# A causal mask added by VectorE, a new layout for the stored values, and two diagonal tiles weighed in one block

## The edit

In the causal layer the mask of the row maxima leaves TensorE: VectorE's `tensor_tensor_reduce` adds a bf16 mask `tri` to the scores of one head and takes the maximum, one instruction for each head where one instruction took up to four heads. For the scores with keys on partitions, the diagonal 128 columns of all four heads become a piece of their own, and two matmuls, ahead of the four score matmuls, write the mask for all heads. In a causal half, the second diagonal tile is no longer weighed before the fourth tile's scores are begun but after them, together with the third. In both layers the values are stored in DRAM in the layout of their SBUF tile, one DMA for each half of a batch, not four, and a group's values are loaded by two DMAs, not one. The rows of ones of the second k tile are issued after the loads of groups 2 and 3, and TensorE waits for them at group 2.

```diff
-        p.v_scr = [nc.dram_tensor(f"v_scr{n}", (GROUPS, S, GH * VW), F32, kind="Internal").ap() for n in range(2)]
+        p.v_scr = [nc.dram_tensor(f"v_scr{n}", (B * HALVES, P, CT * H * VW), F32, kind="Internal").ap() for n in range(2)]
...
 def load_v(p, sp, layer, g):
-    s = g % VSETS
-    sp.dma_start(p.va[s][:].rearrange("p t h c -> p t (h c)"),
-                 p.v_scr[layer][g, :, :].rearrange("(t p) c -> p t c", p=P)).then_inc(p.v_in[layer][s], 16)
+    s, (b, hg) = g % VSETS, divmod(g, NG)
+    for h in range(HALVES):
+        sp.dma_start(p.va[s][:, h * CT:(h + 1) * CT, :, :].rearrange("p t h c -> p t (h c)"),
+                     p.v_scr[layer][b * HALVES + h].rearrange("p (t n) -> p t n", t=CT)[:, :, hg * GH * VW:(hg + 1) * GH * VW]).then_inc(p.v_in[layer][s], 16)
 
 def store_v(sp, scr, b, h, vout, stored):
-    for hg in range(NG):
-        sp.dma_start(scr[bass.ds(b * NG + hg, 1), h * CH:(h + 1) * CH, :].rearrange("o (t p) c -> p (o t) c", p=P),
-                     vout[:, :, hg * GH:(hg + 1) * GH, :].rearrange("p t h c -> p t (h c)")).then_inc(stored, 16)
+    sp.dma_start(scr[bass.ds(b * HALVES + h, 1), :, :].rearrange("o p n -> p (o n)"), vout[:].rearrange("p t h c -> p (t h c)")).then_inc(stored, 16)
...
+        tri = sb("tri", [P, S], BF16) if causal else None
...
         def pieces_of(kt, c):
-            n = heads_a_bank(CH - first_q(kt, c))
-            return [(kt, h, n) for h in range(0, GH, n)]
+            lo = first_q(kt, c)
+            out = []
+            if causal and c * CH + lo == kt * P:
+                out.append((kt, 0, GH, lo, lo + P))
+                lo += P
+            if lo < CH:
+                n = heads_a_bank(CH - lo)
+                out += [(kt, h, n, lo, CH) for h in range(0, GH, n)]
+            return out
...
-                set_ones(p, sp, ks[1], ones_in)
                 for g in range(2, SLOTS):
                     load_qk(p, sp, layer, g, qs[g // 2], ks[g // 2])
+                set_ones(p, sp, ks[1], ones_in)
...
+                if causal:
+                    nc.gpsimd.memset(tri[:], 0.0).then_inc(tri_made, 1)
+                    pool.wait_ge(tri_made, 1)
+                    nc.gpsimd.affine_select(out=tri[:, S - P:S], in_=tri[:, S - P:S], compare_op=ALU.is_ge, fill=MASKED, base=0,
+                                            pattern=[[-1, P]], channel_multiplier=1).then_inc(tri_made, 1)
...
                     dve.wait_ge(ring_full, number + 1)
+                    if causal:
+                        for i in range(heads):
+                            at = place_of(i, width)
+                            scores = ps[:].rearrange("p b c -> p (b c)")[:, at:at + width]
+                            last = nc.vector.tensor_tensor_reduce(scores, scores, tri[:, S - width:S], 1.0, LOWEST, ALU.add, ALU.max, out[:, i:i + 1])
+                        last.then_inc(ring_free, 1)
+                        return
...
-                def mask(ps, base, form, last):
-                    for half in range(2):
-                        cols = slice(half * HALF, P) if form == 0 else slice(0, (half + 1) * HALF)
-                        rows = slice(base, base + HALF)
-                        last = nc.tensor.matmul(ps[:, cols], p.pick[rows, half, :], p.masks[form][rows, half, cols], start=False, stop=half == 1)
-                    return last
+                def mask(ps, base):
+                    for half in (1, 0):
+                        cols, rows = slice(0, (half + 1) * HALF), slice(base, base + HALF)
+                        nc.tensor.matmul(ps[:, :, cols], p.pick[rows, half, :], p.mask[rows, half, cols].unsqueeze(1).broadcast_to([HALF, GH, (half + 1) * HALF]),
+                                         start=half == 1, stop=False)
...
-                            diagonal = causal and hi == width
-                            last = nc.tensor.matmul(ps[:, bank, at:at + hi - lo], q[rows, qt // CT, h + i, qt % CT * P:(qt % CT + 1) * P], k[rows, h + i, lo:hi],
-                                                    start=True, stop=not diagonal)
-                            if diagonal:
-                                last = mask(ps[:, bank, at + hi - lo - P:at + hi - lo], base, 0, last)
+                            at = lo if width > CH else place_of(i, width)
+                            last = nc.tensor.matmul(ps[:, at // CH, at % CH:at % CH + hi - lo], q[rows, qt // CT, h + i, qt % CT * P:(qt % CT + 1) * P], k[rows, h + i, lo:hi],
+                                                    start=True, stop=True)
...
                     for piece in pieces_of(kt, c):
-                        _, h, heads = piece
-                        n = piece_number[g, c, piece]
+                        _, h, heads, lo, hi = piece
+                        n, width = piece_number[g, c, piece], hi - lo
+                        diagonal = causal and c * CH + lo == kt * P
+                        if diagonal:
+                            yield 3 * CH // 2
+                            if n >= SB:
+                                pe.wait_ge(exp_done, n - SB + 1)
+                            mask(s_ps[n % SB][:].rearrange("p (n w) -> p n w", n=heads), base)
...
-                            diagonal = causal and c * CH + lo == kt * P
                             ps = s_ps[n % SB][:, i * width:(i + 1) * width]
-                            last = nc.tensor.matmul(ps, k[rows, h + i, kt * P:(kt + 1) * P], q[rows, c, h + i, lo:CH],
-                                                    start=True, stop=not diagonal)
-                            if diagonal:
-                                last = mask(ps[:, 0:P], base, 1, last)
+                            last = nc.tensor.matmul(ps, k[rows, h + i, kt * P:(kt + 1) * P], q[rows, c, h + i, lo:hi],
+                                                    start=not diagonal, stop=not diagonal or i == heads - 1)
                         last.then_inc(s_full, 1)
...
                         side_by_side(keys_by_queries(g, c, kt), ring_work(g + 1, (g, c), here))
-                        if before:
-                            weigh(*before)
-                        before = (g, c, kt)
+                        if not (causal and first_q(kt, c) == CH // 2):
+                            for step in before:
+                                weigh(*step)
+                            before = []
+                        before.append((g, c, kt))
```

More of the change, by code:

```diff
@@ L63 @@
 MOD_SCALE = 0.1
-MASKED = -1e30
+MASKED, LOWEST = -1e30, -3e38
 class Program:
@@ L93, in build @@
         p.ident = p.sb("ident", [P, P])
-        p.ident_bf = p.sb("ident_bf", [P, P], BF16)
-        p.causal = p.sb("causal", [P, 2, P], BF16)
         p.pick = p.sb("pick", [P, 2, P], BF16)
-        p.masks = [p.sb(f"mask{n}", [P, 2, P], BF16) for n in range(2)]
+        p.mask = p.sb("mask", [P, 2, P], BF16)
         p.ones = p.sb("ones", [2, P])
@@ L109, in build @@
         p.waits_apart = p.sem("waits_apart")
-        constants(p)
-        project_rope(p)
+        with ExitStack() as early:
+            p.ident_bf = p.sb("ident_bf", [P, P], BF16, early)
+            p.causal = p.sb("causal", [P, P], BF16, early)
+            constants(p)
+            project_rope(p)
         with ExitStack() as lasting:
@@ L154, in _ @@
                                         pattern=[[-1, P]], channel_multiplier=1).then_inc(shaped, 1)
[L155 to L158, removed]
+            nc.gpsimd.affine_select(out=p.causal[:], in_=p.causal[:], compare_op=ALU.is_ge, fill=MASKED, base=0,
+                                    pattern=[[1, P]], channel_multiplier=-1).then_inc(shaped, 1)
+            pool.wait_ge(shaped, 3)
             set_ones(p, pool, p.ks[0], p.ones_in)
@@ L163, in _ @@
                     pool.dma_start(p.pick[to, half, :], p.ident_bf[of, :]).then_inc(p.masks_in, 16)
-                    for form in range(2):
-                        pool.dma_start(p.masks[form][to, half, :], p.causal[of, form, :]).then_inc(p.masks_in, 16)
+                    pool.dma_start(p.mask[to, half, :], p.causal[of, :]).then_inc(p.masks_in, 16)
 def set_ones(p, eng, k, done):
@@ L280, in _ @@
                 for h in range(HALVES):
-                    sp.sem_inc(vout_free[h], 16 * NG)
+                    sp.sem_inc(vout_free[h], 16)
                 sp.wait_ge(w_in, 16 * len(NAMES))
@@ L301, in _ @@
                 for h in range(HALVES):
-                    sp.wait_ge(vout_free[h], 16 * NG * 2)
+                    sp.wait_ge(vout_free[h], 16 * 2)
                 for h in range(HALVES):
@@ L309, in _ @@
                 for h in range(HALVES):
-                    wait_apart(p, sp, vout_free[h], 16 * NG * (B + 1))
+                    wait_apart(p, sp, vout_free[h], 16 * (B + 1))
             @block.gpsimd
@@ L332, in _ @@
                 steps(pool, step)
+                pool.wait_ge(p.masks_in, 16 * 8)
             @block.scalar
@@ L414, in step @@
                     dve.wait_ge(v_done, chunk(b, h) + 1)
```

(41 more changed lines are left out.)

8 lines of the change are left out of this document (1 added, 7 removed).

## The computation

```python
def _L0_attn_ref(x, q_w, k_w, v_w, q_b, k_b, v_b, out_w, out_b):
    q, k, v = ...                      # projections with bias, 16 heads; q and k turned by RoPE
    attn = jnp.einsum('bqhd,bkhd->bhqk', q, k) * scaling
    probs = jax.nn.softmax(attn, axis=-1)
    out = jnp.einsum('bhqk,bkhd->bqhd', probs, v)
    return out.transpose(0, 2, 1, 3).reshape(B, S, D) @ out_w.T + out_b

def _attention(x, Wq, Wk, Wv, Wo):     # inside _L0_ffn_ref; its output feeds mod below
    q, k, v = ...
    scores = jnp.einsum('bqhd,bkhd->bhqk', q, k) / np.sqrt(HD)
    causal = jnp.tril(jnp.ones((s, s), bool))
    scores = jnp.where(causal, scores, jnp.finfo(scores.dtype).min)
    probs = jax.nn.softmax(scores, axis=-1)
    out = jnp.einsum('bhqk,bkhd->bqhd', probs, v).reshape(b, s, d)
    return out @ Wo.T
    ...
x = x + _layernorm(_L0_attn_ref(_layernorm(x, axis=-1), ...), axis=-1)
x = x + _layernorm(_L0_ffn_ref(_layernorm(x, axis=-1), ...), axis=-1)
```

## Where the time went without the edit

| what | value |
|---|---|
| time, median of 3 runs | 2185.58 us (2185.11 to 2192.06) |
| the profiled execution's own time | 2186.6 us |
| its span in the trace | 2184.8 us |
| granted TensorE clock, mean over the span | 0.913 |
| busy PE / PE weight loads / DVE / ACT / POOL | 1889.8 / 1075.2 / 1366.5 / 1083.7 / 291.4 us |
| first and last store of a finished half of attention 1 (32 halves) | issued at 1260.6 and 1841.8 us |
| DMA packets | 204,921, of them 78,520 under 512 B and 164,360 under 2 KB |

### Profiler output for the unedited kernel

One profiled execution on the slowest core, in us unless ns is written; L12 is line 12 of the kernel. 1 busy time (PEld: TensorE's weight loads), 2 busy tenths in 40 slices (PEclk: granted clock), 3 DMA queues, 4 the chain that ended last, 5 costly groups with the idle time before them and its releaser, 6 DMA issues. The chain is left out here.

```text
span 2184.8 us, 32454 instructions
## 1 busy us (share of the span) xinstructions
PE 1889.8 (86%) x12440; PEld 1075.2 (49%) x12440; DVE 1366.5 (63%) x1848; ACT 1083.7 (50%) x2034; POOL 291.4 (13%) x256
## 2 busy tenths in 40 slices
PE   4892888888888888896982999999999998999998
PEld 4771333333333333334551555555555553788887
DVE  4873888888888888833771566766666660333333
ACT  1120377777777777773331155555555553333432
POOL 4332000000000000001110460000000000343442
PEclk9995699999999999997996589997889895999999
DMA  5579033345333342001889545473453301111210
GB/s 187 182 189 176 14 47 45 45 63 81 50 47 45 45 61 40 16 9 47 256 242 226 86 76 71 63 106 48 57 76 53 52 17 46 35 43 38 77 39 20
DMA packets 204921, 170.28 MB, mean 78 GB/s; under 512 B 78520, under 2 KB 164360, under 8 KB 204792
## 3 DMA queue, kind: packets, MB, share of 16 engines
q1 hardware_dynamic: 200664, 160.61, 38.1%
q0 software_dynamic: 2192, 5.40, 1.0%
q10 hardware_dynamic: 1936, 2.50, 0.4%
HBM read 95.71 MB, written 71.30 MB: 76 GB/s over the span
## 5 line engine op out<-in xcount | busy, mean ns | idle before, releaser
L694 DVE TENSOR_REDUCE a_rmax<-a_ring 128x1 f32<-128x1024 f32 (+6 forms) x864 | 961.8, 1143 | 375.9 <-PE a_ring L741 233.6
L665 ACT ACTIVATE a_p<-a_s 128x512 f32<-128x512 f32 (+1 forms) x1632 | 848.6, 594 | 548.8 <-PE a_s L781 325.8
L808 PE MATMUL a_o_ps<-a_p,v 128*32 128x512 f32 (+3 forms) x3584 | 464.2, 592 | 0.0
L760 PE MATMUL a_ring<-k,q 48*128 48x512 f32 (+3 forms) x896 | 371.2, 489 | 103.5 <-DMA a_k<-ones 76.3
L781 PE MATMUL a_s<-a_q,a_k 50*128 50x512 f32 (+3 forms) x896 | 344.3, 454 | 26.5 <-ACT a_p L665 26.5
L781 PE MATMUL a_s<-q,k 50*128 50x512 f32 (+3 forms) x896 | 343.3, 453 | 25.3 <-ACT a_p L665 25.3
L760 PE MATMUL a_ring<-a_k,a_q 48*128 48x512 f32 (+3 forms) x896 | 334.4, 445 | 25.7 <-DVE a_rmax L694 24.8
L781 PEld LDWEIGHTS a_s<-a_q,a_k 50*128 50x128 f32 x896 | 162.5, 195 | 258.7 <-ACT a_p L665 176.8
L781 PEld LDWEIGHTS a_s<-q,k 50*128 50x128 f32 x896 | 162.0, 194 | 248.8 <-ACT a_p L665 172.9
L760 PEld LDWEIGHTS a_ring<-k,q 48*128 48x128 f32 x896 | 169.7, 214 | 137.7 <-issue 77.7
L760 PEld LDWEIGHTS a_ring<-a_k,a_q 48*128 48x128 f32 x896 | 151.7, 190 | 36.9 <-DVE a_rmax L694 34.8
(11 more groups left out here) (175 smaller groups left out, 2374.9 us busy)
## 6 DMA issues: line engine op xcount, KB each, us to landing
v<-v_scr SPq DMA_DIRECT2D x32, 512.0 KB, 13.5
q<-q_scr SPq DMA_DIRECT2D x96, 128.0 KB, 7.2
k<-k_scr SPq DMA_DIRECT2D x48, 256.0 KB, 9.1
a_q<-q_scr SPq DMA_DIRECT2D x96, 128.0 KB, 7.4
a_k<-k_scr SPq DMA_DIRECT2D x48, 256.0 KB, 9.4
v_scr<-r_v SPq DMA_DIRECT2D x32, 256.0 KB, 3.2
q_scr<-r_parts SPq DMA_DIRECT2D x16, 512.0 KB, 2.8
k_scr<-r_parts SPq DMA_DIRECT2D x16, 512.0 KB, 2.9
```

What stands on the lines that cost most here:

```text
L665: nc.scalar.activation(probs[j % 2][:, h:h + heads, lo:CH], s_ps[n % SB][:, 0:heads * (CH - lo)].rearrange("p (n w) -> p n w", n=heads), A ...
L694: nc.vector.tensor_reduce(out, scores, AX.X, ALU.max).then_inc(ring_free, 1)
L760: last = nc.tensor.matmul(ps[:, bank, at:at + hi - lo], q[rows, qt // CT, h + i, qt % CT * P:(qt % CT + 1) * P], k[rows, h + i, lo:hi], st ...
L808: last = nc.tensor.matmul(o_ps[h * VW:(h + 1) * VW, lo:CH], va[g % VSETS][:, kt, h, :], probs[j % 2][:, h, lo:CH], start=kt == 0, stop=kt ...
```

## Expected

TensorE was taken to bound the causal stage, with VectorE becoming the second limit. From 2185 us, 70 us for the stage and 33 us for the beginnings were subtracted, giving about 2080 us, range 2020 to 2145.

## Measured

The kernel now needs 1.8% more time.

The changed kernel takes 2221.64 us (median of 4 runs, 2219.16 to 2224.29); 4 runs of the kernel before have a median of 2185.35 us. The ratio is 1.0178, 95% interval 1.0119 to 1.0237: 1.8% slower, where 2080 us was forecast. Ratios leave out a run that is over 1.5% above the fastest of its kernel; in all that follows that is one run, of 2229.35 us.

A forecast was written before the change was run, and what follows sets the result against it.

The forecast's parts named there:

- from less work on TensorE to a shorter group: Causal stage: mask matmuls leaving TensorE cut its time from 37 to 29 us a group, the group's period by 4.5 us.
- The stage was forecast 70 us shorter: Causal stage: a group of four heads takes about 33 us where it took 37.5, some 70 us over the stage.
- Off TensorE: 130 us of work, 8 us a group: Causal stage: of 145 + 35 us of mask matmuls' busy time, about 130 us of TensorE's time goes, as records overlap.
- VectorE: 28 us a group for fused maxima of 0.8 us: Causal row maxima: 32 instructions, 25.6 us a group, 28 with negations and divisions, making VectorE the second limit.
- The risk named as the strongest, an operation at half rate: Fused add and maximum at 1.4 us, VectorE about 47 us a group, time near 2300 us; slower overall given 0.10.
- The beginnings: 30 to 35 us: Start of both attentions: fewer, longer store packets and later ones give back about 15 to 18 us a layer.
- Joint weighing: a few us at most: Causal halves: weighing the second and third diagonal tiles together is worth a few us at most.
- 384 more score matmuls, a quarter of 135 us credited: Keys-by-queries scores: 256 longer masks replace 1024 of 135 us; with 384 more diagonal score matmuls, about a quarter is credited.

## Review

### Why the prediction was wrong

**The main cause.** Drawing the four heads' diagonal blocks together into a piece of its own lowered the clock that TensorE is granted. With that piece alone undone, and all other parts of the change kept, the kernel takes 2133.78 us: 88 us less than the changed kernel's 2221.64 and 52 us less than before. The causal stage goes from 641.3 to 552.3 us and its granted clock from 0.73 to 0.90. A whole group takes 41.0 us at 0.75 in the changed kernel, and 34.4 us at 0.95 or 36.7 us at 0.87 without the piece. At 0.75 a group of the kernel before would take some 42 us (an estimate between its groups of 37.6 us at 0.86 and 49.2 us at 0.61), so the lower clock is enough to account for the whole loss.

**The step that failed** is the one from less work on TensorE to a shorter group. The prediction took work off TensorE (from 37 to 29 us a group of four heads) and held its speed at that of the profile before. The speed is where most of the miss lies: the mean clock of the stage fell from 0.87 to 0.73. The work is the smaller part: at an equal clock its removal is worth some 1 to 2 us a group, not 8. In the kernel before, a group takes 35.7 us at 0.95 and 37.6 us at 0.86; with only the diagonal piece undone, so that TensorE is still rid of the 1024 masks of the row maxima, it takes 34.4 us at 0.95 and 36.7 us at 0.87.

Had the clock stayed at 0.87, the stage would have taken some 540 to 560 us, 20 to 43 less than the 581 us of before. This is an estimate from the stage's span times its mean clock, which is 506 us before and 468 us in the changed kernel; 468 / 0.87 is the lower end, and the upper one allows for some 20 us by which this product sinks with the clock by itself. With the 24 us from the beginnings of the two attentions that gives 2118 to some 2140 us, inside the forecast range of 2020 to 2145 or close to its end. The stage was forecast 70 us shorter and came out 60 us longer; of these 130 us the clock thus makes some 80 to 100, and the work that was put too high the rest.

That the clock makes the time, and does not only go along with it, rests on three measurements. In one trace of the kernel before, groups with the same instructions take 34.3 us at full clock, 37.6 us at 0.86 and 49.2 us at 0.61, and TensorE is busy for 97% of the longest and 94% of the shortest, so it is not waits that lengthen it. Dead matmuls worth 53 us, added to the changed kernel where TensorE stands with gaps, raised the clock of the stage to 0.85, and the time did not rise but fell, from 2221.64 to 2207.73 us by the medians. And nine of ten runs of one program, the changed kernel with another count in its interleaving, go from 2164.57 us at a mean clock of 0.902 to 2196.17 us at 0.884.

The Trainium skill, page "TensorE: Matmul & The Clock Gate", section "What's actually happening", says that "the default state is throttled, and activity releases the throttle". The run with dead matmuls agrees, 0.73 to 0.85. In the changed kernel 9 us without a gap in TensorE's records passed at 0.50 all the same.

**Point by point.**

- *Off TensorE: 130 us of work, 8 us a group.* Too large: some 1 to 2 us a group at an equal clock. The page's busy time of the mask matmuls was read as time that their removal gives back. The 1024 of the ring, put back as dead work, have 152.5 us busy on the page, yet raise the stage's span times its clock by 31 us at most and leave the stage at 639.3 us, where it is 641.3 without them: they run beside the other score stream.
- *VectorE: 28 us a group for fused maxima of 0.8 us.* Not too low: 26.6 us busy in a whole group's 41.0. VectorE did not become a limit: 216.9 of the 243.9 us that it stood idle ahead of the fused maxima it waited for TensorE's scores. A head of 128 columns takes 0.25 us from start to start, one of 512 takes 0.62. With the mask back on TensorE and the plain reduction on VectorE the kernel is 15 us slower by the medians (2236.49 us). The risk named as the strongest, an operation at half rate, did not come.
- *The beginnings: 30 to 35 us.* 24.0 us: 12.5 us at the first attention and 11.5 us more at the second. TensorE's wait there went from 38 to 27 us. The direction was right, the forecast a quarter to a half too large. No run undoes these parts alone.
- *Joint weighing: a few us at most.* Too small: with it undone the changed kernel takes 2253.93 us, 32 us more, and the stage's clock is 0.67 in place of 0.73. The gain goes with the clock; span times clock (453 us without it, 468 with it) shows no work saved.
- *384 more score matmuls, a quarter of 135 us credited.* Whether the piece lowers the work is not shown: with it undone the stage's span times its clock is 29 us higher (497 us), but at a clock of 0.90 against 0.73, and the product rises with the clock by about that much. What was not thought of is what its arrangement does to the clock.

**What stays open** is why the clock comes back in 4 to 7 us with two small mask matmuls behind each diagonal score matmul, and in 20 us with the block for all heads. Part of it is the order in which the two score streams are interleaved: with the block's mask not counted as 768 columns the median fell to 2193.32 us, 28 of the 88 us, though in its trace two groups still ran at 0.53 and 0.57. TensorE's load by the row maxima's masks explains little (2216.9 us with the 1024 masks restored as dead work). Which property of the instructions in a group's first half holds the clock down was not tried.

### What to carry to other kernels

Where TensorE bounds a stage, read its granted clock in that stage, ahead of the sum and after the run: groups of the same instructions at different clocks, in one trace, show what the clock costs (34.3 us at full clock, 49.2 at 0.61). Span times clock shows roughly whether work went away, but only between kernels at about the same clock, for the product sinks with the clock by itself. Taking small matmuls out of a stage that already falls below full clock can cost more than they did, so try the parts of such a change one at a time; here, each undone by itself, the diagonal piece had lost 88 us, the joint weighing gained 32, and the fused maxima some 15, close to what the runs can tell. And busy time of matmuls that run on different rows of the array is not time to be had back: in this stage 152.5 us of it weighed 31 at most.

### What the hardware showed that was not expected

- TensorE's clock stayed at 0.50 through a stretch of 9 us in which its records have no gap (1507 to 1516 us of the changed kernel), in a period that repeats with every group.
- The fused add and maximum is two records on VectorE, the operation (784 ns on average) and a read of the accumulator (142 ns), but they overlap with their neighbours: a 128-column head takes 0.25 us from start to start.

```profile
1500.98 0.33 DVE L708 CUSTOM_DVE_ANT_0 a_ring<-a_ring,a_tri 128x128 f32<-128x128 f32 x1
1501.23 0.14 DVE L708 DVE_READ_ACCUMULATOR2_ANT a_rmax<- 128x1 f32 x1
1501.23 0.33 DVE L708 CUSTOM_DVE_ANT_0 a_ring<-a_ring,a_tri 128x128 f32<-128x128 f32 x1
```

- The same program differs from run to run by its clock: the kernel before by 41 us in 30 runs (2164.22 us at a mean clock of 0.926 to 2204.83 us at 0.901), with time times clock within 1%. Where the clock of a stage falls and rises like this, a median of a few runs is a weak measure.
